# Expert mixtures of a two-layer decoder: low halves made on VectorE, last normalisation and output moved group by group into the second mixture

**Profile.** One profiled execution on the slowest core, in us unless ns is written; L12 is line 12 of the kernel. 1 busy time (PEld: TensorE's weight loads), 2 busy tenths in 40 slices (PEclk: granted clock), 3 DMA queues, 4 the chain that ended last, 5 costly groups with the idle time before them and its releaser, 6 DMA issues. The chain is left out here.

```text
span 2726.7 us, 43301 instructions
## 1 busy us (share of the span) xinstructions
PE 2546.4 (93%) x13772; PEld 1808.8 (66%) x13772; DVE 1697.2 (62%) x3270; ACT 1328.5 (49%) x2164; POOL 978.6 (36%) x585
## 2 busy tenths in 40 slices
PE   8779999999999999999999969768999999997997
PEld 8657777777777777777777758544454454453775
DVE  5766565666566656666566578786776766764312
ACT  0045444555455445554454446415656556565443
POOL 1025555555555555455555622132122121120211
PEclk6589999999999999999999979879999999999898
DMA  3020000000000000000000000033233232330000
GB/s 96 1 91 6 17 23 23 22 0 23 22 23 0 22 23 22 6 17 22 23 11 0 1 0 1 0 117 88 56 76 75 56 87 57 73 76 1 1 0 12
DMA packets 24484, 86.42 MB, mean 32 GB/s; under 512 B 8203, under 2 KB 10696, under 8 KB 23640
## 3 DMA queue, kind: packets, MB, share of 16 engines
q1 hardware_dynamic: 23920, 84.98, 12.0%
q10 hardware_dynamic: 432, 0.07, 0.0%
HBM read 48.61 MB, written 0.82 MB: 18 GB/s over the span
## 5 line engine op out<-in xcount | busy, mean ns | idle before, releaser
L794 POOL TENSOR_TENSOR acc<-acc,p 120x800 f32<-120x800 f32 (+1 forms) x320 | 608.0, 1900 | 534.5 <-ACT p L732 525.5
L645 PE MATMUL pvb<-p,ctxN 120*128 120x400 f32 (+1 forms) x1536 | 581.4, 500 | 4.2 <-DVE oraw L884 3.1
L871 DVE TENSOR_TENSOR p<-ring,krs 120x800 f32<-120x800 f32 (+1 forms) x384 | 378.7, 988 | 266.6 <-PE ring L635 235.5
L711 ACT ACTIVATE sq<-knb 121x512 f32<-121x512 f32 (+1 forms) x372 | 222.4, 598 | 547.5 <-PE knb L567 329.2
L1913 ACT ACTIVATE c_p<-c_ring 120x400 f32<-120x400 f32 (+1 forms) x768 | 344.7, 501 | 270.8 <-PE c_ring L1835 270.8
L732 ACT ACTIVATE p<-p,bias 120x800 f32<-120x800 f32 (+1 forms) x384 | 366.8, 957 | 151.8 <-DVE p L871 150.3
L645 PEld LDWEIGHTS pvb<-p,ctxN 120*128 120x128 f32 (+1 forms) x1536 | 288.4, 189 | 149.1 <-ACT p L732 3.9
L2025 DVE TENSOR_REDUCE c_mx<-c_aux 128x1 f32<-128x480 f32 (+3 forms) x624 | 358.4, 649 | 3.8 <-PE c_aux L1817 0.9
L633 PE MATMUL ring<-qp_high,ctx_high 128*120 128x400 f32 (+1 forms) x768 | 336.6, 438 | 9.0 <-DVE p L871 9.0
L1835 PE MATMUL c_ring<-c_qstack,c_kstack 97*120 97x400 f32 (+1 forms) x768 | 250.9, 408 | 24.1 <-ACT c_p L1913 16.6
L635 PE MATMUL ring<-qp_high,ctx_low 128*120 128x400 f32 (+1 forms) x768 | 264.7, 345 | 0.0
(11 more groups left out here) (259 smaller groups left out, 3852.5 us busy)
## 6 DMA issues: line engine op xcount, KB each, us to landing
c_kstack<-c_khigh SPq DMA_DIRECT2D x128, 180.5 KB, 3.8
ctx_in<-in_ctxT SPq DMA_DIRECT2D x16, 722.0 KB, 4.1
c_ctxT<-in_ctxT SPq DMA_DIRECT2D x16, 722.0 KB, 4.1
c_kstack<-c_klow SPq DMA_DIRECT2D x64, 180.5 KB, 3.7
ctxN<-in_ctxN SPq DMA_DIRECT2D x16, 720.0 KB
w_up<-in_w_up SPq DMA_DIRECT2D x2, 2048.0 KB
w_down<-in_w_down SPq DMA_DIRECT2D x1, 2048.0 KB
w_down<-in_w_down SPq DMA_DIRECT2D x1, 1024.0 KB
```

The source lines that it names most:

```text
L645: t = pe.matmul(pvb[:, a, 0:4 * L], ctxN[u][0:rows(c), c, :], p[s % 4][0:rows(c), a * 4 * L:(a + 1) * 4 * L], start=(c == 0), stop=(c == C ...
L794: pool.tensor_tensor(acc[half][0:r, :], acc[half][0:r, :], p[s % 4][0:r, :], ALU.add).then_inc(s_acc, 1)
L871: dve.tensor_tensor(p[s % 4][0:r, :].rearrange("p (a h l) -> p a h l", a=2, h=4), ring[0:r, 2 * (i % 2):2 * (i % 2) + 2, 0:4 * L].rearrang ...
```

**Timings so far.**

| | us |
|---|---|
| median of 3 runs | 2732.23 (2728.44 to 2732.24) |
| profiled execution, its own time | 2728.57 |
| its span in the trace | 2726.7 |
| TensorE busy in the span | 2546.4 (93%) |
| VectorE busy | 1697.2 (62%) |
| ScalarE busy | 1328.5 (49%) |
| GpSimd busy | 978.6 (36%) |

**Task.**

```python
scores = x_flat @ gate_w + gate_b
topk_vals, topk_idx = jax.lax.top_k(scores, TOP_K)          # TOP_K = 2
topk_probs = jax.nn.softmax(topk_vals, axis=-1)
one_hot = jax.nn.one_hot(topk_idx, NUM_EXPERTS, dtype=x.dtype)
combine = jnp.einsum('tk,tke->te', topk_probs, one_hot)
h = jax.nn.relu(jnp.einsum('td,edf->etf', x_flat, W1) + b1[:, None, :])
y = jnp.einsum('etf,efd->etd', h, W2) + b2[:, None, :]
out = jnp.einsum('te,etd->td', combine, y)
...
x = _layernorm(x + _L1_ffn_ref(...), axis=-1)
```

**Patch.** VectorE, instead of GpSimd, makes the low halves; they are spread over its first group. In ScalarE's order the constants (`pick_of` and `shareT`) come after the copies of the last group's tokens, and in the gated mixture one Silu comes after two copies of shares; TensorE waits for the constants after the shares' transposes. In the second mixture, each group's tokens are normalised in the group that follows (the last after the loop), and a block of the sync engine writes each group out. VectorE's groups of the second mixture are no longer a loop but written out.

```diff
@@ decoder
-            mixture(nc, "e1", k, x, xT, *tiles, gated=False)
-        norm_tokens(nc, "n6", k, x, out=out)
+            mixture(nc, "e1", k, x, xT, *tiles, gated=False, out=out)
@@ TensorE
     (turn_shares)
                 pe.wait_ge(s_st, GROUPS)
+                pe.wait_ge(s_const, 3 if gated else 2)
     (first_group)
                 pe.wait_ge(s_xh, GROUPS)
-                pe.wait_ge(s_const, 3 if gated else 2)
@@ low halves: the same two subtractions, the engine's argument is now dve
-        def low_parts(pool):
-            low_weights(pool, 0)
-            low_weights(pool, 1)
-            low_tokens(pool, 0)
-            low_weights(pool, 2)
-            low_weights(pool, 3)
-            for g in range(1, GROUPS):
-                low_tokens(pool, g)
@@ normalize_all
             normalize(dve, 0)
+            low_weights(dve, 0)
             statistics(dve, 2)
+            low_tokens(dve, 0)
             normalize(dve, 1)
@@ new
+        def last_statistics(dve, g):
+            dve.wait_ge(s_add, g + 1)
+            for a in range(4):
+                dve.bn_stats(last_stats[:, a, :],
+                             x[:, bass.ds(4 * g + a, 1), :].rearrange("l b d -> l (b d)")).then_inc(s_last_stat, 1)
+            for a in range(4):
+                dve.wait_ge(s_last_stat, 8 * g + a + 1)
+                dve.bn_aggr(last_mv[:, a, :], last_stats[:, a, :]).then_inc(s_last_stat, 1)
+
+        def last_root(act, g):
+            act.wait_ge(s_last_stat, 8 * g + 8)
+            act.activation(last_sd[:, :], last_mv[:, :, 1], ACT.Sqrt, bias=k["eps"][0:L, 0:1]).then_inc(s_last_sd, 1)
+
+        def last_normalize(dve, g):
+            dve.wait_ge(s_last_sd, g + 1)
+            dve.reciprocal(last_rstd[:, :], last_sd[:, :]).then_inc(s_last_rstd, 1)
+            dve.wait_ge(s_last_rstd, g + 1)
+            for a in range(4):
+                xb = x[:, bass.ds(4 * g + a, 1), :].rearrange("l b d -> l (b d)")
+                dve.tensor_scalar(xb, xb, last_mv[:, a, 0:1], last_rstd[:, a:a + 1],
+                                  ALU.subtract, ALU.mult).then_inc(s_last, 1)
@@ gated mixture: ScalarE's first group
                     keep_tokens(act, 2)
+                    keep_tokens(act, 3)
                     constants(act)
-                    keep_tokens(act, 3)
...
                     take_ups(0, 1)
-                    silu(0, 1)
                     take_shares(act, 0, 0)
                     take_shares(act, 0, 1)
+                    silu(0, 1)
@@ gated mixture: VectorE's first group
                     clip(0, 0)
+                    low_weights(dve, 1)
                     choose(dve)
                     clip(0, 1)
                     for e in range(2, E):
                         clip(0, e)
                         weigh(dve, 0, e - LAG)
+                        if e in (2, 4):
+                            low_weights(dve, e // 2 + 1)
+                        if e in (3, 5, 6):
+                            low_tokens(dve, (3, 5, 6).index(e) + 1)
@@ second mixture: ScalarE
-                    constants(act)
                     hide(0, 1)
                     keep_tokens(act, 3)
+                    constants(act)
...
                         hide(g, e)
+                        if e == 2:
+                            last_root(act, g - 1)
                 groups(act, group, first_group)
+                last_root(act, 3)
@@ second mixture: VectorE
                     for e in range(E):
-                        if e == 0 and not first(g):
+                        if e == 0:
                             add_turned(dve, g - 1)
+                            last_statistics(dve, g - 1)
                         weigh(dve, g, e)
+                        if e == 3:
+                            last_normalize(dve, g - 1)
 
                 def first_group():
                     normalize_all(dve)
+                    low_weights(dve, 1)
                     choose(dve)
-                    group(0)
-                groups(dve, group, first_group)
+                    for e in range(E):
+                        weigh(dve, 0, e)
+                        if e in (0, 2):
+                            low_weights(dve, e // 2 + 2)
+                        if e in (3, 4, 5):
+                            low_tokens(dve, e - 2)
+                first_group()
+                for g in range(1, GROUPS):
+                    group(g)
                 add_turned(dve, 3)
+                last_statistics(dve, 3)
+                last_normalize(dve, 3)
+
+            @block.sync
+            def _(sp):
+                for g in range(GROUPS):
+                    sp.wait_ge(s_last, 4 * g + 4)
+                    sp.dma_start(out[:, 4 * g:4 * g + 4, :], x[:, 4 * g:4 * g + 4, :]).then_inc(s_out, 16)
+                sp.wait_ge(s_out, 16 * GROUPS)
```

More of the change, by code:

```diff
@@ L944, in _, with mixture @@
                 add_out(B, LATE_OUT + i, B - 1, 1, 0)
-def mixture(nc, tag, k, x, xT, w_up, b_up, w_down, b_downT, router, r_row, gated):
+def mixture(nc, tag, k, x, xT, w_up, b_up, w_down, b_downT, router, r_row, gated, out=None):
     N = 4 * L
@@ L1013, in mixture @@
         SLOTS = 4 // products
+        if out is not None:
+            last_stats = n.sb(f"{tag}_last_stats", [L, 4, 6])
+            last_mv = n.sb(f"{tag}_last_mean_var", [L, 4, 2])
+            last_sd, last_rstd = n.sb(f"{tag}_last_sd", [L, 4]), n.sb(f"{tag}_last_rstd", [L, 4])
+            s_last_stat = n.sem(f"{tag}_last_stat_s")
+            s_last_sd = n.sem(f"{tag}_last_sd_s")
+            s_last_rstd = n.sem(f"{tag}_last_rstd_s")
+            s_last = n.sem(f"{tag}_last")
+            s_out = k["norm_sems"][-1]
         wide3 = [L, B, E]
@@ L1204, in constants, with low_weights, low_tokens @@
             act.activation(shareT[:, :], k["zero"][:, 0:1].to_broadcast([D, T]), ACT.Copy).then_inc(s_const, 1)
-        def low_weights(pool, i):
-            pool.wait_ge(s_wh, i + 1)
-            pool.tensor_tensor(w_low[:, 2 * i:2 * i + 2, :], w_up[:, 2 * i:2 * i + 2, :],
+        def low_weights(dve, i):
+            dve.wait_ge(s_wh, i + 1)
+            dve.tensor_tensor(w_low[:, 2 * i:2 * i + 2, :], w_up[:, 2 * i:2 * i + 2, :],
                                w_high[:, 2 * i:2 * i + 2, :].bitcast(F32), ALU.subtract).then_inc(s_wl, 1)
-        def low_tokens(pool, g):
-            pool.wait_ge(s_xh, g + 1)
-            pool.tensor_tensor(x_low[:, tokens_of(g)], xT[:, tokens_of(g)], x_high[:, tokens_of(g)].bitcast(F32),
+        def low_tokens(dve, g):
+            dve.wait_ge(s_xh, g + 1)
+            dve.tensor_tensor(x_low[:, tokens_of(g)], xT[:, tokens_of(g)], x_high[:, tokens_of(g)].bitcast(F32),
                                ALU.subtract).then_inc(s_xl, 1)
-        def low_parts(pool):
-            low_weights(pool, 0)
-            low_weights(pool, 1)
-            low_tokens(pool, 0)
-            low_weights(pool, 2)
-            low_weights(pool, 3)
-            for g in range(1, GROUPS):
-                low_tokens(pool, g)
         def statistics(dve, g):
@@ L1362, in first_group @@
                 def first_group():
-                    low_parts(pool)
                     for e in range(LAG + 1, E):
```

**Estimate beforehand.** TensorE was taken to bound the mixtures in full swing, with serial openings and a serial tail also on the path; 2732.2 - 6 (second mixture) - 5 (gated mixture) - 9 (tail) = 2712 us, range 2704 to 2721.

**Outcome.**

| | before, us | after, us |
|---|---|---|
| median | 2732.24 (2728.44 to 2735.96, 5 runs) | 2705.16 (2704.73 to 2708.67, 5 runs) |
| profiled execution, its own time | 2728.57 | 2704.73 |
| its span | 2726.7 | 2702.8 |

A forecast was written before the change was run, and what follows sets the result against it.

The forecast's parts named there:

- GpSimd's subtractions hold VectorE up by 4.2 us: Mixture openings: four normalising tensor_scalar took 5.29 us beside GpSimd's w_low subtractions and should take 1.05 with GpSimd idle.
- First up product forecast 6.5 us after the mixture's start: Mixture openings: statistics 2.3, normalisation 1.1, w_low 1.3, statistics 1.2, x_low 0.5; 6 us earlier than 12.8.
- 5 us for the gated mixture: Gated mixture: same opening, small router gain from later constants, but 4 us of low halves enter a busy VectorE.
- remaining low halves: Gated mixture: 4 us of low halves enter a VectorE already busy for 33.95 of 40 us.
- 6 us for the second mixture: Second mixture's opening: 6 us saved, as the first up product comes 6 us earlier.
- 9 us for the ending: Tail after the last addition: 16.0 us falls to 7 with a quarter left, its transfer 4 us against 6.5.
- The way to the other side: Openings: tensor_scalar not slowed by GpSimd, 7 us of low halves lengthen each VectorE chain; 2737 us; slower given 0.03.

**Why the prediction was right, and which term was too small.**

The main cause of the 27 us is that two serial pieces, the openings of the mixtures and the ending, were shortened while TensorE's work stayed as it was. The profiled execution of before lay 3.7 us below its median and the one after 0.4, so their spans differ by only 23.9 us. In them the first mixture lost 5.2 us, the second 10.4 and the ending 10.15; 2.0 us went the other way ahead of all of it, in work that is the same in both and varied by 3.8 us among six kernels. The prediction was 2712 us with a range of 2704 to 2721; 2705.16 was measured, near the lower end, because the forecast of 20 us was short by 4.4 us in the second mixture and 1.2 in the ending.

**Openings: GpSimd's subtractions hold VectorE up by 4.2 us. Right, and the main mechanism.** Four normalising instructions took 5.29 us before and 1.12 after. Beside GpSimd's subtractions sixteen normalising instructions of an opening took 14.2 us; without them 4.5. A kernel that kept the change and only added idle subtractions on GpSimd, which nobody waits for, brought that sum to 11.5 us and put the first up product 4.17 us later in each mixture; with the low halves on GpSimd again it was 5.33 us later, and the program took 2715.94 us. So 4.2 of the 5.3 us by which the first up product came earlier are due to a quiet GpSimd; the other 1.2 us, the difference of the two kernels, go with subtractions that are quicker (1.22 against 2.34 us each) and stand in VectorE's own order, and no run tells these two apart. The Trainium skill, page "SBUF — State Buffer", section "Who interferes with whom", says that VectorE in a two-port mode, which `tensor_scalar` can enter, and GpSimd contend for a shared pair of ports, that whoever issues first has it for the whole instruction, and that the other is blocked. The traces agree in that VectorE got about one instruction through per subtraction of GpSimd, 2.3 us apart; in which mode the instruction ran no run here shows.

**First up product forecast 6.5 us after the mixture's start. Right in kind; it came at 7.50 us in both mixtures.** The terms added up ended with `x_low`, which was done at 6.1 us (2514.65 plus 0.54, counted from 2509.11). Missing was that TensorE's program transposes the second group's sequences ahead of the first product, and these had to be normalised after `x_low`: the second group's four normalising instructions began at 6.2 us and the transposes at 6.6.

**5 us for the gated mixture. Right: 5.2.** Making the low halves on VectorE was worth 3.9 us there and the new order of the constants 1.3, whichever way the other stood; the 1.3 is little more than the 1.0 us by which two kernels with the same first mixture differ. Against the kernel with the low halves alone put back, 5.2 of the 5.3 us of the first up product were still there at the first product with the experts' shares, and 3.9 at the last sum. The loss lies where VectorE makes its remaining low halves, which the prediction had feared; that they are its cause no run shows alone.

**6 us for the second mixture. Mis-sized: 10.4.** The term counted the first up product and nothing behind it. That product came 5.3 us earlier; from it to the first step of the router's choice another 3.2 us were saved (13.31 to 10.11, at a granted clock of 0.63 and then 0.79), and 2.3 in the stretch behind, of which 0.5 were lost again later. Both parts of the change act there. With the low halves alone put back on GpSimd the mixture was 7.8 us longer, 2.1 of them between that product and the choice; with the order of ScalarE's constants alone put back it was 3.9 us longer, 2.4 of them there. The two together are 10.4, less than 3.9 plus 7.8, because the savings overlap.

The prediction gave the later constants a small worth in the gated mixture and none here. But before the change TensorE idled 1.24 us ahead of the last logits, behind ScalarE's constants, and then ran eight down products at half clock:

```profile
2537.30 1.29 PE L1049 MATMUL e_turned<-router,xT 128*100 128x8 f32 x8 [1.24 <-ACT xT L1196]
2538.44 5.68 PE L1098 MATMUL e_down<-e_hid,w_down 128*128 128x400 f32 x8
```

With the constants alone put back it idled 2.48 us and the products took 5.59 us; after the change they were 0.59 and 2.93. The 2.93 is in part luck: in three other kernels with the new order and 0.59 us of idle time these products took 4.62 or 4.63 us. The mixture does not hang on it, for in one of them, whose openings are those of the changed kernel, it was only 0.44 us longer.

**9 us for the ending. Right: 10.15.** From the last sum of parts to the end of the span were 18.43 us before and 8.28 after. The computation behind the last addition fell from 9.46 to 2.90 us (expected 3) and the last transfer from 6.52 to 2.93 us; 4 had been put down for it. With the ending alone put back it took 18.44 us again, and the program 2718.36. The normalisation of the other groups cost nothing that can be seen: from the second group's first sum of parts to the last sum the mixture took 109.75 us before and after.

**The way to the other side did not come about:** the prediction gave 2737 us if GpSimd did not slow VectorE's instructions, and the idle subtractions show that it does.

**What to carry to other kernels.**

Where VectorE's cheap instructions are several times longer in one stage than in another, look at what GpSimd does in the same microseconds: moving GpSimd's work onto VectorE can shorten VectorE's own chain. Price a reordering by all the idle time of TensorE that it removes in the stage, not by the first product alone; the speed of the products behind an idle time is less sure (2.93 or 4.63 us here behind the same 0.59 us). A last step over all data is worth doing in pieces behind the groups that finish it when the limiting engine is another one; what stays is a piece's computation and its smaller transfer.

**What the runs showed of the hardware that was not expected.**

The hold-up goes both ways, and it is not tensor_scalar's alone. In the first group of the changed kernel's second mixture VectorE's subtraction for `w_low` began 0.16 us before one of GpSimd's additions, whose median is 1.05 us:

```profile
2547.76 1.22 DVE L1217 TENSOR_TENSOR e_w_low<-w_up,e_w_high 128x1024 fp32r<-128x1024 f32 x1
2547.92 1.96 POOL L1196 TENSOR_TENSOR e_total<-e_total,e_part 128x400 f32<-128x400 f32 x1 [6.35 <-DVE e_part L1183]
```

The addition ended 0.90 us after VectorE's subtraction and was 0.91 us longer than usual. In the three other kernels with low halves on VectorE the same addition took 1.96 or 1.97 us, and 1.05 in the one that had them back on GpSimd. The section of the Trainium skill named above (page "SBUF — State Buffer") says as much: a VectorE instruction with two SBUF inputs contends with a GpSimd instruction that reads SBUF. The traces agree, by these two rows and the four other additions.
